# Moving the weights' maxima and their trip through DRAM within a pair of slots, and the FFN's magnitudes from the last body to the first

### Which function is being tuned?

```python
x = x + attn(layernorm(x), w_qkv, w_out)   # 16 heads, softmax(q k^T / sqrt(128)) v, then @ w_out
x = x + ffn(layernorm(x), w1, w2, w3)

def quantize(w):                           # for w1, w2, w3
    gamma = mean(abs(w))
    return clip(round(w / (gamma + 1e-8)), -1, 1)

def ffn(x, w1, w2, w3):
    hidden = sigmoid(x @ quantize(w1).T) * (x @ quantize(w2).T)
    return hidden @ quantize(w3).T
```

### What was edited?

The column of maxima is reduced in the third quarter of the even slot; its store is issued behind the third quarter's transposes and its load behind the fourth quarter's, in that same even slot. All steps of w_scale stand in the fourth quarter of the odd slot, and the three splits of the weights follow in the first three quarters of the next even slot, with w_out's split in the fourth. The FFN's weights are loaded in the first slot of the first body, and their magnitudes and sums are taken in that body; the sums are stored and loaded in the first slot of the last body, through a tile of their own (sum_spread), and the thresholds and ternary weights follow at every second quarter.

```diff
--- before.py
+++ after.py
@@ -115,6 +115,7 @@
         neg16 = stage[:, 2 * KD * F + FT * D:2 * KD * F + FT * D + FT * D // 2].bitcast(F16)
 
         spread = stage[:, 6144 - 4 * P:6144]
+        sum_spread = stage[:, 6144 - 8 * P:6144 - 5 * P]
 
         pf = prob[:, :, :].rearrange("p b c -> p (b c)")
         sig = pf[:, 0:2 * CH].rearrange("p (s n) -> p s n", s=2)
@@ -289,8 +290,10 @@
                 n = columns.stop - columns.start
                 sp.dma_start(place.rearrange("(p j) -> p j", j=n), cst[:, columns]).then_inc(landed, 16)
 
-            def values_in(place, n, landed):
-                sp.dma_start(spread[:, 0:P * n], place[None, :].broadcast_to([P, P * n])).then_inc(landed, 16)
+            def values_in(place, n, landed, onto=spread):
+                sp.dma_start(onto[:, 0:P * n], place[None, :].broadcast_to([P, P * n])).then_inc(landed, 16)
+
+            sums = rows_of(0, 3)
 
             raw_load(0, 0)
             raw_load(1, 1)
@@ -334,10 +337,11 @@
                         continue
 
                     z, turn = 1 - r // 2, it + 1 + r // 2
-                    if r % 2 == 1:
-                        sp.wait_ge(ident_set, 1)
-                        sp.wait_ge(w_max, n + 3)
-                        values_out(rows_of(z, 2), both(W_MAX, z), max_out[z])
+                    if last and r == 0:
+                        sp.wait_ge(max_in[0], 16 * BODIES)
+                        sp.wait_ge(g_sum, 1)
+                        values_out(sums, slice(G_SUM, G_SUM + 3), sum_out)
+                    maxima = r % 2 == 0 and not (last and r == 2)
                     for i in range(CT):
 
                         pvs, tiles = sp.compute_val(g), sp.compute_val(4 * g + 5 + i)
@@ -351,17 +355,18 @@
                             sp.wait_ge(pv_done, pvs)
                         sp.wait_ge(p_lo, tiles)
                         turn_low((r + 1) % 2, i)
-                        if i == 0 and r % 2 == 1:
+                        if i == 2 and maxima:
+                            sp.wait_ge(ident_set, 1)
+                            sp.wait_ge(w_max, n + 3)
+                            values_out(rows_of(z, 2), both(W_MAX, z), max_out[z])
+                        if i == 3 and maxima:
                             sp.wait_ge(ident_set, 1)
                             sp.wait_ge(max_out[z], 16 * turn)
                             values_in(rows_of(z, 2), 2, max_in[z])
-                        if i == 0 and last and r == 2:
-                            sp.wait_ge(g_sum, 1)
-                            values_out(rows_of(1, 3), slice(G_SUM, G_SUM + 3), sum_out)
-                        if i == 1 and last and r == 2:
+                        if i == 0 and last and r == 0:
                             sp.wait_ge(sum_out, 16)
-                            values_in(rows_of(1, 3), 3, sum_in)
-                    if first and r == BODY - 1:
+                            values_in(sums, 3, sum_in, sum_spread)
+                    if first and r == 0:
                         ffn_weights()
 
             bodies(sp, body)
@@ -431,18 +436,15 @@
                             low(i, 4 * g + 4 + i, 16 * g + 16)
                         if r % 2 == 0:
 
-                            if i == 0 and not (first and r == 0) and not last:
-                                split(par, 1, n + 2)
-                            if i == 1 and not (first and r == 0) and not last:
-                                split(par, 2, n + 2)
-                            if i == 2:
+                            if i < 3 and not (first and r == 0) and not last:
+                                if i == 0:
+                                    gp.wait_ge(w_scaled, n + 2)
+                                    gp.wait_ge(v_done, 2 * n + 2)
+                                split(par, i, n + 2)
+                            if i == 3:
                                 if not first:
                                     gp.wait_ge(out_b, 2 * n - 2)
                                 split_wo(par, n)
-                        elif i == 3 and not last:
-                            gp.wait_ge(w_scaled, n + 3)
-                            gp.wait_ge(v_done, 2 * n + 4)
-                            split(1 - par, 0, n + 3)
 
             bodies(gp, body)
 
@@ -792,8 +794,8 @@
                             v_high(1 - par, r % 2, bank_a(r))
                         if i == 2 and not (first and r == 0):
                             o_high((r + 1) % 2, g - 1, first=first and r == 1)
-                        if last and 1 <= CT * r + i < 7:
-                            magnitude(CT * r + i - 1)
+                        if first and 0 <= CT * r + i - 8 < 6:
+                            magnitude(CT * r + i - 8)
                         if not (last and r == BODY - 1):
                             exponential((r + 1) % BODY, i, (r + 1) // 2 % 2, 4 * g + 4 + i)
                             p_high(i, 4 * g + 4 + i, 16 * g + 16)
@@ -928,9 +930,9 @@
                 return nc.vector.tensor_reduce(col(W_MAX + 2 * par), w_raw[:, par, :, :].rearrange("p k n -> p (k n)"), X,
                                                ALU.max, apply_absolute_value=True)
 
-            def across(z_out, columns, op):
-
-                return nc.vector.tensor_reduce(cst[:, z_out], spread[:, 0:P * columns].rearrange("q (p j) -> q j p", j=columns),
+            def across(z_out, columns, op, of=spread):
+
+                return nc.vector.tensor_reduce(cst[:, z_out], of[:, 0:P * columns].rearrange("q (p j) -> q j p", j=columns),
                                                X, op)
 
             def w_scale(par, landed, m, before):
@@ -987,7 +989,7 @@
 
             def thresholds():
                 dve.wait_ge(sum_in, 16)
-                step(across(slice(G_ALL, G_ALL + 3), 3, ALU.add))
+                step(across(slice(G_ALL, G_ALL + 3), 3, ALU.add, sum_spread))
                 step(nc.vector.tensor_scalar(cst[:, THR:THR + 3], cst[:, G_ALL:G_ALL + 3], 1.0 / (F * D), EPS_Q,
                                              ALU.mult, ALU.add))
                 step(nc.vector.tensor_scalar(cst[:, THR:THR + 3], cst[:, THR:THR + 3], 0.5, None, ALU.mult))
@@ -1148,10 +1150,13 @@
                             add_out(batch_of(it - 1) if r < 2 else batch_of(it), (r + 2) % BODY, 1, o_ps[r % 2], g - 2)
                         if i == 0 and r == TURN_R + 1:
                             turned_high()
-                        if r % 2 == 1 and i >= 2 and not (last and r == 3):
-                            w_scale(1 - par, None, 2 * i - 3, n + 1)
+                        scaling = r % 2 == 1 and i == 3 and not (last and r == 3)
+                        if scaling:
+                            w_scale(1 - par, 16 * (it + 1 + r // 2), 0, n + 1)
                         if m >= 0:
                             norm_step(m)
+                        if scaling:
+                            w_scale(1 - par, None, 1, n + 1)
                         if i in (1, 2) and has_kq(r, last):
                             dve.wait_ge(kq_hi, 2 * g + 6 + i)
                             bank = (bank_a, bank_b)[i - 1](r)
@@ -1162,6 +1167,8 @@
                         if i == 3 and has_v(r, last):
                             dve.wait_ge(v_hi, g + 3)
                             v_low(1 - par, r % 2, bank_a(r))
+                        if scaling:
+                            w_scale(1 - par, None, 2, n + 1)
                         if m >= 0:
                             norm_step(m + 1)
                         if i == 2 and not (first and r == 0):
@@ -1173,29 +1180,27 @@
                                 exponent_scales(par)
                             if i == 1:
                                 out_scale(1 - par, 0)
-                                w_scale(1 - par, 16 * (it + 1 + r // 2), 0, n + 1)
-                            if i == 2:
-                                w_scale(1 - par, None, 2, n + 1)
-                            if i == 3:
-                                out_scale(1 - par, 1)
+                        if r % 2 == 0 and i == 0 and not (first and r == 0):
+                            out_scale(par, 1)
                         if first and r == 0 and i == 1:
                             out_scale(0, 1)
                         if i == 3:
                             row_scales(r, g, par)
-                        if i == 3 and r % 2 == 0 and not (last and r == 2):
+                        if scaling:
+                            w_scale(1 - par, None, 3, n + 1)
+                        if i == 2 and r % 2 == 0 and not (last and r == 2):
                             w_maximum(1 - r // 2, 16 * (KD + (KD + 1) * (it + 1 + r // 2))).then_inc(w_max, 1)
                         if m >= 0:
                             norm_step(m + 2)
-                        if last:
-                            m = CT * r + i
-                            if m == 0:
-                                pad()
-                            elif m == 7:
```

(14 more changed lines are left out.)

### What did one profiled run look like?

How to read it: one execution, slowest core, us unless ns; L and a number is a source line. 1 busy time by engine, 2 the same in 40 slices (tenths; PEclk the granted TensorE clock), 3 DMA queues, 4 the chain that set the end, 5 groups by cost and what they waited for, 6 DMA issues and landing times.

```text
span 2398.4 us, 46996 instructions
## 1 busy us (share of the span) xinstructions
PE 2186.0 (91%) x13120; PEld 1162.3 (48%) x13120; DVE 1730.7 (72%) x3920; ACT 1516.3 (63%) x2168; POOL 1493.2 (62%) x903
## 2 busy tenths in 40 slices
PE   3889999999999999999999999999999999999699
PEld 2445444544454445444544454445445454554355
DVE  5656777776777777877787777777767776777686
ACT  2656666666666666666666666666666766667444
POOL 2656766676667667766776677667666776676300
PEclk9999999999999999999999999999999999999899
DMA  4787777777787677777776777777767776777401
GB/s 112 147 151 149 138 141 139 149 141 139 138 150 139 134 140 153 140 142 133 153 143 137 135 150 140 139 136 146 142 134 137 151 147 135 137 150 144 83 27 44
DMA packets 1172040, 322.89 MB, mean 135 GB/s; under 512 B 1095264, under 2 KB 1171360, under 8 KB 1172000
## 3 DMA queue, kind: packets, MB, share of 16 engines
q1 hardware_dynamic: 1172000, 322.40, 69.6%
HBM read 49.55 MB, written 4.26 MB: 22 GB/s over the span
## 4 chain that ended last, share of the span: by engine, by line
issue 46%; POOL 40%; PE 7%; DVE 3%; DMA 2%; POOLq 1%; SPq 1%; ACT 1%; DVEq 0%; ACTq 0%
POOL p_hl L411 26%; POOL w_hl L389 4%; POOL w_hl L395 3%; POOL w_raw L392 3%; PE s_ps L641 2%; POOL wo_raw L401 2%; POOL wo_hl L399 1%; DMA stage<-rows 1%; PE s_ps L492 1%; PE o_ps L508 1%; PE o_ps L685 1%; PE u_ps L685 1%; POOL wo_hl L403 1%; DVE mx L1036 1%; POOLq L410 1%
## 5 line engine op out<-in xcount | busy, mean ns | idle before, releaser
L411 POOL TENSOR_TENSOR p_hl<-prob,p_hl 128x1024 f16<-128x1024 f32 x512 | 1091.1, 2131 | 737.6 <-ACT p_hl L732 716.9
L723 ACT ACTIVATE prob<-s_ps,nbias,cst 128x1024 f32<-128x1024 f32 x512 | 616.6, 1204 | 729.6 <-DVE nbias L1038 724.9
L1036 DVE TENSOR_REDUCE mx<-s_ps 128x1 f32<-128x1024 f32 x512 | 623.6, 1218 | 212.7 <-PE s_ps L492 210.5
L492 PE MATMUL s_ps<-kT,qT 128*128 128x512 f16 x3072 | 763.9, 386 | 3.9 <-ACT prob L723 3.8
L508 PE MATMUL o_ps<-pT,v 128*128 128x512 f16 x3072 | 749.0, 380 | 3.6 <-DMA pT<-p_hl 3.6
L732 ACT CAST p_hl<-prob 128x1024 f16<-128x1024 f32 x512 | 535.1, 1045 | 44.4 <-ACT prob L723 0.4
L508 PEld LDWEIGHTS o_ps<-pT,v 128*128 128x128 f16 x3072 | 301.8, 98 | 371.1 <-issue 13.8
L492 PEld LDWEIGHTS s_ps<-kT,qT 128*128 128x128 f16 x3072 | 299.9, 99 | 321.7 <-issue 20.9
L470 PE MATMUL u_ps<-xnT,w_hl 128*128 (+1 forms) x1518 | 370.6, 380 | 15.4 <-DVE acc L1061 9.5
L933 DVE TENSOR_REDUCE cst<-stage 128x2 f32<-128x256 f32 (+1 forms) x66 | 28.6, 433 | 362.8 <-DMA stage<-rows 362.8
L520 PE MATMUL u_ps<-wo_hl,o_hl 128*128 128x256 f16 x768 | 112.1, 285 | 154.6 <-DVE kT L1024 138.1
(11 more groups left out here) (105 smaller groups left out, 1836.1 us busy)
## 6 DMA issues: line engine op xcount, KB each, us to landing
w_raw<-w_qkv SPq DMA_DIRECT2D x132, 192.0 KB, 2.8
pT<-p_hl SPq DMA_TRANSPOSE x1024, 3.3
wo_raw<-w_out SPq DMA_DIRECT2D x64, 128.0 KB, 2.8
stage<-rows SPq DMA_DIRECT2D x64, 128.0 KB, 3.7
out<-acc SPq DMA_DIRECT2D x8, 512.0 KB, 2.9
acc<-x SPq DMA_DIRECT2D x1, 2944.0 KB, 14.1
acc<-x SPq DMA_DIRECT2D x1, 1152.0 KB, 8.8
rows<-cst SPq DMA_DIRECT2D x64, 1.0 KB, 3.2
```

Of the source, the lines that this page charges most:

```text
L411: nc.gpsimd.tensor_tensor(p_hl[:, i, LO, :], prob[:, i, :], p_hl[:, i, HI, :], ALU.subtract).then_inc(p_lo, 1)
L492: last = nc.tensor.matmul(s_ps[i % 2][:, half * CH:(half + 1) * CH], qT[:, par, a, c * CH + i * P:c * CH + (i + 1) * P], kT[:, par, b, hal ...
L723: nc.scalar.activation(prob[:, i, :], s_ps[i % 2][:, :], ACT.Exp, bias=nbias[:, c:c + 1], scale=col(EXP_SC + head_par), accum_out=rsum[:, ...
L1036: nc.vector.reduce_max(mx[:, c:c + 1], s_ps[i % 2][:, :], X).then_inc(s_max, 1)
```

### How fast was the old version?

| quantity | value |
|---|---|
| median of 3 runs | 2387.52 us (2382.97 to 2391.15) |
| profiled execution | 2400.16 us, span 2398.4 us |
| TensorE (PE) busy | 2186.0 us (91%) |
| VectorE (DVE) busy | 1730.7 us (72%) |
| ScalarE (ACT) busy | 1516.3 us (63%) |
| GpSimd (POOL) busy | 1493.2 us (62%) |
| store of the maxima, rows<-cst | x64, median 3.2 us from issue to landing |
| load of the spread maxima, stage<-rows | x64, 128 KB, median 3.7 us |
| GpSimd: one low half of p, L411 | mean 2131 ns |
| GpSimd: splits of w_qkv, L389 and L395 | mean 1468 ns and 1657 ns |

### Did it help?

New time over old: 0.9275, so faster.

The kernel after the change takes 2214.46 us (median of 4 runs, 2213.41 to 2216.93) against 2388.82 us before on the same chip: ratio 0.9275, 95% interval 0.9256 to 0.9294, so 174 us faster. The prediction was 2260 us with a range of 2228 to 2310; the direction was right, the gain was under-estimated by 46 us.

A forecast was written before the change was run, and what follows sets the result against it. The prediction took TensorE, busy 91% of the span, to bound the kernel. Its sum was 2387.5 - 138 (wait gone) + 25 (given back) - 12 (the end) = 2262 us; it predicted 2260 us, range 2228 to 2310.

The forecast's parts named there:

- The main cause: Steady stage, once per pair of slots: VectorE's 362.8 us wait for the spread maxima delays TensorE's w_out projection; 138 us gone.
- Why it disappears: Even slot's earlier store and load put values in SBUF near 1126 us; VectorE asks only in odd slot's fourth quarter, near 1131.
- the price of a stall: TensorE's wait in front of the projection by w_out, counted as 138.1 us in 62 times.
- The given-back time: Steady stage: VectorE's extra 0.7 us before additions to acc and GpSimd's possibly late weights' split; 0.4 us per pair, 25 us.
- The end: Last body: thresholds' load holds VectorE, TensorE's projection waits 9.5 us; magnitudes and sums done in first body remove about 12 us.
- The way to a slower kernel: SyncE's 3.2 us store wait stops transposes in 62 pairs: 198 us back, about 2436 us; chance of slower 0.04.

### Why the prediction named the right wait and put its price too low

**The main cause, right.** The prediction said that VectorE's wait for the load of the spread maxima is what holds TensorE once per pair of slots, and that the change takes it away. Shown: the wait went from 362.8 us in 66 times to 10.6 us in 2, and TensorE's wait for it in front of the projection by w_out, 138.1 us, disappeared. With the trip through DRAM and the use of its values both put back into the odd slot, and all else as after the change, the kernel took 2428.63 us against 2443.64 us for the kernel before on the same chip: 0.6% of gain is left of 7.25%.

**Why it disappears, half needed.** The prediction counted on both moves: the load earlier, and VectorE's question for it later. Either one alone gives nearly all. On a chip where the kernel before took 2419.43 us, the kernel took 2218.77 us with the trip put back and the question late, and 2227.66 us with the trip early and the question put back; there VectorE still waits 107.6 us in 65 times and TensorE hardly feels it. In one pair of the kernel before VectorE asked 1.0 us before the load was even issued, and read 3.7 us after the issue, as the load landed. With the late trip it asks and reads 4.8 us after the issue, which is enough; after the change 9.4 us. The Trainium skill, "DMA: Bandwidth & Descriptors", section "Rules for kernel authors", says to issue a transfer early and wait for its semaphore late so that its fixed setup cost overlaps with compute; the traces agree, and show that here one of the two was enough.

**The step that failed: the price of a stall was taken as idle time alone.** Every term of the prediction's sum, 125 us of gain in all, was idle time of TensorE. The idle time did fall, by 140.2 us between the profiled executions; that alone would have left the kernel near 2249 us. But TensorE's busy time fell too, from 2186.0 to 2140.4 us for the same 13120 matmuls, and for these 45.6 us the prediction has no term. They alone take its sum from 2262 to 2216 us, against 2214.46 us measured. That this comes so near is partly luck: the idle time fell by 15 us more than forecast, and the profiled execution of the kernel before was 11 us above its median, which nearly cancel.

Behind the busy time is the clock. The kernel before was granted 1.2 GHz in 95.6 us of its span, the kernel after in 17.1 us, and 2.4 GHz in the rest. In the steady stage (from 200 us to 200 us before the end) the kernel before has 15 half-clock stretches, that is stretches at 1.2 GHz, of 3.4 us each, and the kernel after none. A stall of TensorE of 2.0 to 2.9 us begins shortly before each: behind one of them six matmuls of the scores take 2.77 us instead of 1.46. The sign was in the profile before: a mean granted clock of 0.98 over the span, and 0.87 to 0.93 in windows of 70 to 75 us near both ends.

That a stall brings the clock down, and not the load or the old order of transfers, is shown by a pause of VectorE, four added reductions per pair of slots, put into the kernel after the change. No transfer's place was changed, and yet TensorE stalled over 3 us per pair, 51 half-clock stretches stood in the steady stage, each beside a stall, and TensorE was busy for 2246.5 us. With two added reductions all 14 stalls of 3.3 us had such a stretch beside them, and two of the 14 stalls of 2.1 us.

The Trainium skill, "TensorE: Matmul & The Clock Gate", section "Terms", puts the penalty at the throttled time x (1 - K/N), K/N being the granted share of the clock, so half of that time at half clock: (95.6 - 17.1) / 2 = 39 us as an estimate by it, of the 45.6 us measured; the rest is not attributed. Of the 95.6 us, 51.2 us lie in the steady stage beside the stalls; what brought the clock down in the first and the last 200 us was not tried.

**The given-back time, too high.** The prediction held 25 us for VectorE's added steps in front of the additions to acc and for splits on GpSimd that might reach TensorE late. Neither shows: TensorE's wait for acc in front of the projection of q and k fell from 9.5 to 2.3 us, and there is no wait for the splits. TensorE's idle time between 200 us and the last body is 10.5 us in all after the change, nearly all of it 15 waits of 0.7 us in front of transposes, which the prediction did not name.

**The end, about right in size.** The prediction took 12 us for magnitudes and sums moved away from the last body. TensorE's idle time from the last body on fell from 22.7 to 13.0 us, so by 9.7 us, of which 2.1 us were one more stall of the main kind. Of the waits in front of the projection by w_out that no row put down to an engine, 16.5 us with one of 9.5 us, 1.3 us are left. Two other waits stand there, of 4.6 us for an exponential and of 5.0 us for a transpose. In front of the first VectorE, which makes the exponential's bias, spends 2.11 and 1.91 us in two small scaling steps that lie beside GpSimd's instructions and 0.88 us on the ternary weights; which of them decides was not tried. With both halves of the main move undone 15 us (0.6%) remained for the FFN's part, the earlier reduction and the order of the splits together.

**The way to a slower kernel, which didn't come.** SyncE's wait for the store in front of the transposes was priced at up to 198 us and the time at about 2436 us; with the 25 us given back, which that time leaves out, it would have been 2460 us. The wait is 4.5 us in 4 times. Between store and load stand two transposes of 1.23 us each and a wait for GpSimd's low half; in one pair the load follows 4.0 us behind the store, whose median to landing was 3.2 us before the change.

### What carries over to other kernels?

A stall of TensorE that comes back once per loop costs its idle time and, where the granted clock shows dips beside it, the slower matmuls behind it: here the busy time that went along was a third more (45.6 on 140.2 us). Before a wait is priced, compare the mean length of the same matmul where it stalls and where it doesn't, and look at the granted clock. For a small round trip through DRAM, count the time from the load's issue to its first read, and move whichever end is easier to move.

### What did the runs show of the hardware that was not expected?

A small VectorE instruction can take as long as a GpSimd instruction beside it. In the kernel after, the step that scales five columns takes 0.23 us when GpSimd stands still and 1.66 us when it begins just behind the start of a GpSimd subtraction (start us, length us, engine, instruction):

```profile
1026.54 1.65 POOL L400 TENSOR_TENSOR w_hl<-w_raw,w_hl 128x768 f16<-128x768 f32 x1
1026.56 1.66 DVE L1053 TENSOR_SCALAR rlm<-rl,cst 128x5 f32<-128x5 f32 x1
...
1043.23 0.23 DVE L1053 TENSOR_SCALAR rlm<-rl,cst 128x5 f32<-128x5 f32 x1
```

Over the 128 of them, the 63 that begin inside a GpSimd instruction take 1.36 us in the mean, the other 65 0.23 us. The two ends are within 0.03 us of each other in the pair shown, and 62 of the 63 end within 0.05 us of the end of a GpSimd instruction. The Trainium skill, "SBUF — State Buffer", section "Terms", calls the port pair that VectorE and GpSimd share an exclusive lock held for the whole instruction, whose loser fully blocks; the rows agree. It also fits the cost of a pause put on VectorE: with 4.6 us of added reductions per pair of slots the same step took 1.61 us in the mean instead of 0.79, and TensorE stalled over 3 us where 2.2 us were expected. That these steps alone make the difference was not tried.

What remains open is how short a stall must be to leave the clock at 2.4 GHz: of the 60 stalls in the steady stage before, 45 have no half-clock stretch beside them, some of them longer than others that have one. The experiments with shorter pauses did not make short stalls in every pair.
